# Spread stages of a graph network: rows turned first and normalised in the turned layout

### What is the reference?

```python
def _layernorm(x, axis=-1, eps=1e-05):
    m = jnp.mean(x, axis=axis, keepdims=True)
    v = jnp.var(x, axis=axis, keepdims=True)
    return (x - m) / jnp.sqrt(v + eps)
...
    # layer 1 ends in a batch norm over the nodes: a scale and an offset for each feature
    h = jnp.maximum(_layernorm(x, axis=-1), 0.0)
    x = x + _L1_gnn_ref(h, edge_index, L1_gnn_W, L1_gnn_gamma, L1_gnn_beta)
    # layers 2 and 3 read h[src] and h[dst] of each edge
    h = jnp.maximum(_layernorm(x, axis=-1), 0.0)
    x = x + _L2_gnn_ref(h, src, dst, ...)
    h = jnp.maximum(_layernorm(x, axis=-1), 0.0)
    x = x + _L3_gnn_ref(h, edge_attr_4, ...)
```

### Which lines change?

The raw rows of XD are copied by DMA into Y and turned by TensorE. ScalarE adds the offset, per feature and so per partition, on the way out of PSUM. One product with (identity - averages) takes the mean off, ScalarE squares, a second product averages the squares into every feature's row, and ScalarE makes the reciprocal root of the full 128x512 tile by Ln and Exp. GpSimd multiplies it with the flag of last edges, which is loaded from a new list last_d (written in an earlier stage, not shown). VectorE keeps ReLU times that factor, and the scans, which read SBUF in place of PSUM.

```diff
+        W0F = W0S[:].rearrange("p a b d -> p (a b d)")
+        AVERAGE, UNCENTRE = W0F[:, 0:P], W0F[:, P:2 * P]
         gb = big[0][:, 0:128]
         bn = big[1][:, 0:64 * 8]
         with nc.Block() as block:
@@ -1332,6 +1337,12 @@
             @block.vector
             def _(dve):
+                nc.vector.memset(AVERAGE, 0.0).then_inc(sem("bn averages"), 1)
+                dve.wait_ge(sem("bn averages"), 1)
+                for h in range(2):
+                    nc.vector.memset(AVERAGE[h * D:(h + 1) * D, h * D:(h + 1) * D], 1.0 / D).then_inc(sem("bn averages"), 1)
+                dve.wait_ge(sem("bn averages"), 3)
+                nc.vector.tensor_tensor(UNCENTRE, ident[:], AVERAGE, ALU.subtract)
                 q = sem("bn steps")
                 m, m2, sq, v = (bn[:, n * D:(n + 1) * D] for n in range(4))
                 nc.vector.tensor_reduce(m, PS[4][:].rearrange("p (c d) -> p d c", d=D), AX.X, ALU.add).then_inc(q, 1)
@@ -1370,46 +1381,64 @@
 
 
 
+        def flat_rows(t):
+            return t[:].rearrange("p a d -> p (a d)")
+        YT, SQT, LV = ([flat_rows(t) for t in ts] for ts in (XC, SQ, G))
+        H_FLAT = [t[:].rearrange("p a b d -> p (a b d)") for t in H]
+        RSM, HM = [t[:, 0:512] for t in H_FLAT], [t[:, 512:1024] for t in H_FLAT]
+        LS = [big[2 + k][:, 0:256].bitcast(BF16) for k in range(2)]
+
         def spread(name, make_z=False):
             stage_over()
             with nc.Block() as block:
                 @block.gpsimd
                 def _(pool):
-                    def body(i, r, k):
+                    def offset(i):
                         down = i * -1 + (NPAIR - 1)
                         xd = rows(XD[:, bass.ds(down * 512, 512)])
-                        if make_z:
-
-                            nc.gpsimd.tensor_tensor(ZT[:], rows(HH[:, bass.ds(down * 512, 512)]), bcd(AB[:]), ALU.mult).then_inc(sem(name + " ah"), 1)
-                            pool.wait_ge(sem(name + " ah"), i + 1)
-                            pool.sem_inc(sem(name + " pool turn"), 1)
-                            nc.gpsimd.tensor_tensor(xd, xd, ZT[:], ALU.add).then_inc(sem(name + " z"), 1)
-                            pool.wait_ge(sem(name + " z"), i + 1)
-                        else:
-
-                            pool.wait_ge(sem(name + " y free"), i + 1)
-                            pool.sem_inc(sem(name + " pool turn"), 1)
-                            nc.gpsimd.tensor_tensor(Y[k][:], xd, bcd(CB[:]), ALU.add).then_inc(sem(name + " y"), 1)
-                    if not make_z:
-                        pool.sem_inc(sem(name + " y free"), 2)
+                        nc.gpsimd.tensor_tensor(ZT[:], rows(HH[:, bass.ds(down * 512, 512)]), bcd(AB[:]), ALU.mult).then_inc(sem(name + " ah"), 1)
+                        pool.wait_ge(sem(name + " ah"), i + 1)
+                        pool.sem_inc(sem(name + " pool turn"), 1)
+                        nc.gpsimd.tensor_tensor(xd, xd, ZT[:], ALU.add).then_inc(sem(name + " z"), 1)
+                        pool.wait_ge(sem(name + " z"), i + 1)
+
+                    def body(i, r, k):
+                        if make_z and exists(i + 3):
+                            offset(i + 3)
+                        pool.wait_ge(sem(name + " rstd"), i + 1)
+                        pool.wait_ge(sem(f"{name} last landed {k}"), 32 * r + 32)
+                        pool.sem_inc(sem(name + " pool turn"), 1)
+                        nc.gpsimd.tensor_tensor(RSM[k], LV[k], LS[k], ALU.mult).then_inc(sem(name + " masked"), 1)
+                    if make_z:
+                        for i in range(3):
+                            offset(i)
                     rounds(pool, body)
 
                 @block.sync
                 def _(sp):
-                    def store(i):
-
+                    def copy(i, k):
                         down = i * -1 + (NPAIR - 1)
-                        sp.wait_ge(sem(name + " z"), i + 1)
-                        sp.dma_start(edge_rows(ta, down), XD[:, bass.ds(down * 512, 512)]).then_inc(sem(name + " z written"), 16)
-                    load_flags(sp, FL[0], same_next_d, NPAIR - 1, name + " flags landed 0")
-                    load_flags(sp, FL[1], same_next_d, NPAIR - 2, name + " flags landed 1")
+                        if make_z:
+                            sp.wait_ge(sem(name + " z"), i + 1)
+                            sp.dma_start(edge_rows(ta, down), XD[:, bass.ds(down * 512, 512)]).then_inc(sem(name + " z written"), 16)
+                        sp.dma_start(flat_rows(Y[k]), XD[:, bass.ds(down * 512, 512)]).then_inc(sem(f"{name} copied {k}"), 16)
+                    copy(0, 0)
+                    copy(1, 1)
+                    for i in range(2):
+                        load_flags(sp, LS[i], last_d, NPAIR - 1 - i, f"{name} last landed {i}")
+                        load_flags(sp, FL[i], same_next_d, NPAIR - 1 - i, f"{name} flags landed {i}")
 
                     def body(i, r, k):
-                        if make_z:
-                            store(i)
                         if exists(i + 2):
                             down = i * -1 + (NPAIR - 3)
+                            sp.wait_ge(sem(name + " turned"), i + 1)
+                            sp.sem_inc(sem(name + " sp turn"), 1)
+                            copy(i + 2, k)
+                            sp.wait_ge(sem(name + " masked"), i + 1)
+                            sp.sem_inc(sem(name + " sp turn"), 1)
+                            load_flags(sp, LS[k], last_d, down, f"{name} last landed {k}")
                             sp.wait_ge(sem(name + " spread"), 4 * i + 4)
+                            sp.sem_inc(sem(name + " sp turn"), 1)
                             load_flags(sp, FL[k], same_next_d, down, f"{name} flags landed {k}")
                     rounds(sp, body)
                     if make_z:
@@ -1418,73 +1447,90 @@
                 @block.scalar
                 def _(act):
                     load_log_exp(act)
-                    act.sem_inc(sem(name + " kept"), 2)
-                    ln_square(act, 0, name, 0)
-                    ln_rstd(act, 0, name, 0)
+
+                    def offset(i, k):
+                        act.wait_ge(sem(name + " turned"), i + 1)
+                        if not (isinstance(i, int) and i < 2):
+                            act.wait_ge(sem(name + " centred"), i - 1)
+                        nc.scalar.activation(YT[k], PS[k][:], ACT.Identity, bias=col(C_C)).then_inc(sem(name + " y"), 1)
+
+                    def deviation(i, k):
+                        act.wait_ge(sem(name + " centred"), i + 1)
+                        nc.scalar.activation(SQT[k], PS[2 + k][:], ACT.Square).then_inc(sem(name + " squares"), 1)
+                        act.wait_ge(sem(name + " var"), i + 1)
+                        if not (isinstance(i, int) and i < 2):
+                            act.wait_ge(sem(name + " masked"), i - 1)
+                        nc.scalar.activation(LV[k], PS[4 + k][:], ACT.Ln, bias=col(C_EPS)).then_inc(sem(name + " log"), 1)
+                        act.wait_ge(sem(name + " log"), i + 1)
+                        nc.scalar.activation(LV[k], LV[k], ACT.Exp, scale=-0.5).then_inc(sem(name + " rstd"), 1)
+                    offset(0, 0)
+                    deviation(0, 0)
+                    offset(1, 1)
 
                     def body(i, r, k):
                         down = i * -1 + (NPAIR - 1)
                         if exists(i + 1):
-                            ln_square(act, 1 - k, name, i + 1)
-                            ln_rstd(act, 1 - k, name, i + 1)
+                            deviation(i + 1, 1 - k)
+                        if exists(i + 2):
+                            offset(i + 2, k)
                         act.wait_ge(sem(name + " spread"), 4 * i + 4)
                         nc.scalar.activation(HH[:, bass.ds(down * 512, 512)], big[k][:, 0:512], ACT.Copy).then_inc(sem(name + " kept"), 1)
                     rounds(act, body)
 
                 @block.tensor
                 def _(pe):
+                    def turn(i, r, k):
+                        pe.wait_ge(sem(f"{name} copied {k}"), 16 * r + 16)
+                        for j in range(4):
+                            ins = nc.tensor.transpose(PS[k][:, j * P:(j + 1) * P], Y[k][:, 2 * j:2 * j + 2, :].rearrange("p a d -> p (a d)"), ident[:])
+                        ins.then_inc(sem(name + " turned"), 1)
+
+                    def centre(i, k):
+                        pe.wait_ge(sem(name + " y"), i + 1)
+                        if not (isinstance(i, int) and i < 2):
+                            pe.wait_ge(sem(name + " h"), i - 1)
+                        nc.tensor.matmul(PS[2 + k][:], UNCENTRE, YT[k], start=True, stop=True).then_inc(sem(name + " centred"), 1)
+
+                    def variance(i, k):
+                        pe.wait_ge(sem(name + " squares"), i + 1)
```

(72 more changed lines are left out.)

### What does the profiler show before the change?

One profiled execution on the slowest core, in us unless ns is written; L12 is line 12 of the kernel. 1 busy time (PEld: TensorE's weight loads), 2 busy tenths in 40 slices (PEclk: granted clock), 3 DMA queues, 4 the chain that ended last, 5 costly groups with the idle time before them and its releaser, 6 DMA issues. The chain is left out here.

```text
span 3195.5 us, 28970 instructions
## 1 busy us (share of the span) xinstructions
PE 1942.2 (61%) x6118; PEld 981.6 (31%) x6118; DVE 2293.2 (72%) x4054; ACT 894.6 (28%) x1488; POOL 1613.9 (51%) x2088
## 2 busy tenths in 40 slices
PE   2389999965555311244444311788785878778785
PEld 2244444422222201122222210444442333333332
DVE  6767777767777699588888788566663766666664
ACT  0000000001111122233333222333332545555453
POOL 1177777744444370544444021555554466666664
PEclk9889999977777655666666555899997888889897
DMA  2134444421111011111111000122222333333330
GB/s 57 34 94 124 124 124 123 124 63 41 41 41 37 18 54 60 28 33 33 33 33 33 19 21 23 49 61 60 59 62 59 98 89 87 89 96 91 90 97 30
DMA packets 124312, 202.17 MB, mean 63 GB/s; under 512 B 38107, under 2 KB 58990, under 8 KB 123421
## 3 DMA queue, kind: packets, MB, share of 16 engines
q1 hardware_dynamic: 81910, 163.72, 16.9%
q0 software_dynamic: 38400, 37.35, 6.2%
q10 hardware_dynamic: 3958, 0.63, 0.1%
HBM read 163.46 MB, written 66.46 MB: 72 GB/s over the span
## 5 line engine op out<-in xcount | busy, mean ns | idle before, releaser
L1111 POOL DMA_INDIRECT G<-ta,ST x400 | 434.9, 1087 | 528.0 <-ACT ST L1105 274.8
L1000 PE MATMUL ps<-big,W0S 128*128 128x512 f32 x800 | 354.6, 597 | 7.6 <-DVE big L1040 7.6
L1116 PE MATMUL ps<-ident,H 128*128 128x128 f32 x500 | 123.5, 395 | 348.5 <-DVE H L881 348.5
L1963 POOL DMA_INDIRECT out_dram<-XG,SCT x200 | 255.3, 1277 | 109.0 <-issue 58.1
L1111 POOL DMA_INDIRECT G<-tb,ST x200 | 194.3, 972 | 185.5 <-issue 147.5
L865 ACT ACTIVATE SQ<-XC 128x512 f32<-128x512 f32 x200 | 125.5, 628 | 564.7 <-DVE XC L860 537.2
L938 POOL DMA_INDIRECT G<-in_x_dram,ST x200 | 192.5, 963 | 157.8 <-ACT ST L905 98.1
L1116 PEld LDWEIGHTS ps<-ident,H 128*128 128x128 f32 x500 | 89.0, 205 | 444.7 <-DVE H L881 401.5
L946 POOL DMA_INDIRECT XG<-in_x_dram,ST x200 | 190.3, 952 | 62.5 <-issue 62.5
L1000 PEld LDWEIGHTS ps<-big,W0S 128*128 128x128 f32 x800 | 149.9, 192 | 177.8 <-issue 169.8
L894 DVE TENSOR_TENSOR_SCAN S<-FL,CR,ps 64x512 f32<-64x512 bf16 x100 | 127.7, 1277 | 105.1 <-PE ps L1116 71.4
(11 more groups left out here) (418 smaller groups left out, 4966.2 us busy)
## 6 DMA issues: line engine op xcount, KB each, us to landing
ta<-XD SPq DMA_DIRECT2D x50, 256.0 KB, 2.1
W0S<-ew_d SPq DMA_DIRECT2D x25, 512.0 KB, 5.3
TY<-rcnt_d SPq DMA_DIRECT2D x25, 512.0 KB, 3.8
ta<-in_x_dram SPq DMA_DIRECT2D x25, 500.0 KB
tb<-in_x_dram SPq DMA_DIRECT2D x25, 500.0 KB
G<-in_x_dram SPq DMA_DIRECT2D x50, 250.0 KB
out_dram<-XG SPq DMA_DIRECT2D x50, 250.0 KB
TY<-thi_d SPq DMA_DIRECT2D x25, 256.0 KB, 3.3
```

The lines of the kernel that those rows point to most:

```text
L1000: ins = nc.tensor.matmul(PS[2 + 2 * h + m][:], W0S[:, g, 2 * m:2 * m + 2, :].rearrange("p l o -> p (l o)"), MASKED[h][g], start=(g == 0), ...
L1111: nc.gpsimd.indirect_dma_start(G[k][:, c, :], None, table, bass.IndirectOffsetOnAxis(ap=ST[k][:, 0, c:c + 1], axis=0)).then_inc(sem(f"{nam ...
L1116: ins = nc.tensor.transpose(out[:, j * P:(j + 1) * P], hrow(k, j), ident[:])
L1963: nc.gpsimd.indirect_dma_start(out, bass.IndirectOffsetOnAxis(ap=SCT[:, k, c:c + 1], axis=0), ROW[k][:, c, :], None, bounds_check=N - 1, o ...
```

### How long did it take before?

| | |
|---|---|
| time, median of 3 runs | 3191.91 us (3190.56 to 3195.74) |
| profiled execution: its time, its span | 3197.23 us, 3195.5 us |
| busy over the span: PE, DVE, ACT, POOL | 61%, 72%, 28%, 51% |
| first spread stage, 1106 to 1292 us: DVE, ACT, POOL, PE busy | 168.4, 45.8, 68.2, 27.9 us of 186.0 |
| second spread stage, 1830 to 1995 us: DVE, ACT, POOL, PE busy | 140.2, 43.3, 28.4, 27.9 us of 165.0 |
| TensorE's granted clock in both stages | 0.50 |
| first stage: starts of the first and the last of its 50 scans | 1113.7, 1285.3 us |
| one normalising operation (L881), one carry copy (L1481) on DVE | 0.69, 0.15 us |
| products of 128x512 f32 in layer 0 (L1000): busy time of the 800 | 354.6 us |

### Faster or slower?

Slower: a run takes 0.99% more time than it did.

The change made the kernel slower: 3223.89 us (median of 4 runs, 3221.49 to 3227.87) against 3192.49 us before, a ratio of 1.0099 with a 95% interval of 1.0081 to 1.0116. That is 31 us or 1%, well clear of the scatter of either kernel; it is three times the 10 us that the prediction's sum gave, and just inside its range.

A forecast was written before the change was run, and what follows sets the result against it. The prediction took a loop over two pairs to bound the spread stages, 6.5 us a pair in the second and about 7.0 in the first; terms of +1, -1, +8 and +2 gave +10 us, so 3202 us, range 3150 to 3228.

The forecast's parts named there:

- the prediction's sum: Whole kernel: second stage about +1, first stage -1, fills +8, constants and extra list +2, so +10 us.
- the freed VectorE would not set the time: Spread stages: VectorE falls to about 3.75 us a pair; the 150 us saving would come only if it still bound.
- a loop over two pairs: Spread stages: scans, flags, copy, turn, variance product, root, mask, scans take 13.0 us for two pairs in the second stage.
- the turn: TensorE in the loop over two pairs: turning a copied pair takes 1.2 us.
- the price of a product: TensorE in the spread stages: one 512-column product at half clock takes about 1.0 us, estimated as twice 0.44 us.
- its case for the other side: Both stages: turning leaves the loop, ScalarE's five passes with the product bound at 4.6 us a pair, 3090 us; faster 0.35.
- The starting point: Second stage before the change: 6.47 us from one pair's scan to the next pair's.
- the store ahead of the copy: First stage: the 256 KB store adds 0.35 us of issue and some transfer, so about 7.0 us a pair.
- The fill and the constants: Each stage's longer fill costs about 4 us more; the constants and the extra list cost about 2 us.
- steady state: The two spread stages apart from their fills: about -1 us in the first, +1 us in the second.

### Why the change was slower, and where the prediction stood

**The main cause.** The change takes VectorE's busy time in the two spread stages from 313 to 194 us, but it turns a stage that was bound by one busy engine into one bound by hand-overs. Two loops hold it. In the one, a pair goes through ScalarE and TensorE in turn (offset, mean product, square, variance product, Ln, Exp), and the next pair's offset is made only behind this Exp: 6.85 us a pair, of which the two f32 products take 4.15. In the other, TensorE turns pair i+2 ahead of the variance product of pair i+1, and that turn waits for a copy which SyncE issues only after the scans of pair i-1 and the flags: 13.8 us for two pairs in the second stage, more in the first, where the copy is issued behind a 256 KB store. The runs show both: with the variance product ahead of the turn the kernel took 3210.2 us, with the products in bf16 3186.9 us, and with both 3124.4 us, against 3223.9 us for the change and 3192.5 us before. Either edit alone runs into the other loop. In the first stage slower scans come on top, as told below.

**The prediction that the freed VectorE would not set the time was right.** It said that a loop over two pairs (scans, flags, copy, turn, variance product, root, mask, scans) would keep the pairs near their old time. That loop is there. Its terms by the trace, second stage: from the scans' end to the copy's issue 1.85 us (1.75 foretold), from there to the turn 2.43 us (2.4), the turn about 0.9 to 1.1 us (1.2), Exp's end to the end of the scans 5.1 to 5.4 us (5.2). But it is not what holds the second stage alone: with the variance product ahead of the turn, and so without this loop, that stage still took 6.77 us a pair.

**The step that failed was the price of a product.** The prediction put a 128x512 f32 product at half clock at 1.0 us, twice the 0.44 us that 354.6 us busy for 800 instructions gives. Those 800 instructions are 400 products: 16 products a pair over 25 pairs, and the trace shows every f32 product of 128x512 as two instructions ("x2", 2.07 us together at the granted clock of 0.50; 25 variance products of a stage are listed as x50). The count beside the row and the number of calls in the program would have told. One more microsecond in a loop over two pairs is 0.5 us a pair, or 12 us a stage; with the turn 0.3 us shorter than foretold, the loop came to 13.8 us in place of 13.0.

**The same mistake hid the second loop.** The prediction had ScalarE's five passes with one product at about 4.6 us a pair, as its case for the other side, and left out that the mean product lies in that chain as well. With two products of 2.07 us it is 6.85 us, longer than VectorE's old 6.35 us in the second stage. So the way to a faster kernel that the prediction named, the turn out of the loop and about 3090 us, gave 3210.2 us when it was run with f32 products. With products of 0.6 us (bf16) and the variance product moved, the stages did run at 4.9 to 5.4 us a pair and the kernel at 3124 us; so a faster outcome can be had, but this program's order and its f32 products don't let it through.

**The first stage had one more cost that no term held.** The prediction kept the scans at 1.27 us. They now read two operands in SBUF, where before one lay in PSUM, and in the first stage, where GpSimd runs three tensor operations a pair, they took 1.61 us on average (144.5 us for all 100 scans, less 50 x 1.28 for the second stage), and 21 of the 50 took more than 1.8 us. With that operand back in PSUM, beside the same GpSimd operations, they took 1.28 us, GpSimd's add of XD went from 1.89 to 1.27 us, the stage fell from 7.47 to 7.10 us a pair, and the kernel took 3218.9 us, against 3223.9 (a gain close to the scatter, while the stage's own is clear). The trace bears out what the Trainium skill's page "SBUF — State Buffer", section "SBUF: two separate sides", says of this pair: a VectorE operation with two inputs in SBUF and a GpSimd operation that reads SBUF share a port pair, and one waits for the other. In the second stage, with one GpSimd operation a pair that runs before the scans, they stay at 1.28 us.

**The starting point was off as well.** The prediction took 6.47 us a pair for the second stage before, from one distance between two scans. The distances alternate, and the mean over the stage is 6.35 us, so that its own 6.5 us would have meant 4 us more and not 1. For the first stage it added 0.5 us a pair for the store ahead of the copy; with the scans at 1.28 us that stage took 7.10 us a pair against 6.79 in the second, so 0.3 us.

**The fill and the constants were sized right.** The first scan of each stage comes 5.0 and 4.8 us later than before (4 foretold each), since copy, turn, offset, two products, square, Ln, Exp and mask all go by for one pair before it; the constants and the list added 1.3 us ahead of the first stage (2 foretold). The sum of the prediction, +10 us, missed about 20 us of steady state, 9.2 and 10.7 us where it had -1 and +1. The direction and the reason that VectorE's saving would be lost came out; that the time stayed within the range is owed to its upper end of 3228 us and not to the sum, since the product, the scans and the starting point were all off the same way, with only the turn and the store off the other way.

**What stays open.** The last 1200 us, which the change doesn't touch, were 4.4 us shorter in the profiled execution of the changed kernel than in the one before. From the first scan of the last pair to the end, the six profiled kernels, the one before, the changed one and its four variants, took 1210.1, 1205.6, 1209.4, 1202.2, 1207.2 and 1205.7 us, so a few microseconds there are the scatter between executions. The profiled execution before, 3197.23 us, was also 4.7 us over its median; that is why the spans differ by 27 us and the medians by 31. What holds the fastest variant at 5.4 us a pair in the first stage stays open.

### What carries over to other kernels?

When work is spread over idle engines, add up the round trip of one item through all of them, and the waits that the in-order program of each engine adds, before counting the bottleneck's saved time: here 119 us less on the busiest engine bought 31 us more. Look for everything that stands in program order ahead of the step on the path (a turn that waits for a copy, a copy behind a flag load), and expect two nearly equal loops, of which removing one shows little. Price an operation by how many instructions the row counts for one call of the program.

### What did the runs show of the hardware?

- A 128x512 f32 product is two instructions, 2.07 us together at the granted clock of 0.50; in bf16 it is one of 0.61 us at the same clock, so f32 costs 3.4 times as much here. The Trainium skill's page "FP8 and Floating Point Precision", section "TensorE Precision Notes", has full f32 as four passes through the array. The trace shows no passes; the ratio of 3.4 would fit four of them if each instruction also held a fixed 0.18 us, which is an estimate fitted to these two numbers and not measured.
- More work on TensorE did not bring the clock up for good: its busy time in a spread stage went from 28 to 111 us, and the granted clock from 0.50 to 0.58 and 0.59 on average. In the run with the variance product first, with 117 us of TensorE work in the 168 us of the first stage, it stayed at 0.50. No run isolates what made the difference.
- VectorE's scan of 64x512 with both operands in SBUF took 1.61 us on average and up to 1.92 us beside GpSimd's tensor operations, and 1.28 us with one operand in PSUM, beside the same operations. GpSimd was held up too: its 128x512 add took 1.89 us in the first case and 1.27 us in the second (medians of 21).
